# Strassen's seven products for the gate and up projections of a transformer layer on eight cores

## The chip, the cores and the metric

One Trainium2 chip (trn2). All 8 cores run the same program, each on one sequence of the batch. The metric is the device time in microseconds of the slowest core, the median of several runs.

## The reference, cut to what matters

One layer, per core S = 4096 tokens of width 1024. x1 = x + LN(attention(LN(x))), then out = x1 + LN(FFN(LN(x1))). The attention is block-sparse (blocks of 64 tokens, 16 heads): a sliding window of three blocks, the first and last block for all, and full attention for the first and last block. The feed-forward part, with integer weights in -127..127:

```
wg, wu, wd = w_gate / 127, w_up / 127, w_down / 127
gate = einsum('bsd,hd->bsh', x, wg)      # d = 1024, h = 3072
up   = einsum('bsd,hd->bsh', x, wu)
y    = einsum('bsh,dh->bsd', silu(gate) * up, wd)
```

## The kernel before, in words

Engines are programmed one by one; each runs its instructions in program order and waits on semaphores (`need`); `sig` counts an instruction's end. TensorE is TE or PE, VectorE DV or DVE, ScalarE AC or ACT, GpSimd PO or POOL, SyncE SY or SP. SP and POOL issue the DMAs, each queue in order.

**Attention.** After a start-up, the loop over 64 slots n = (chunk c of 512 tokens, head pair u) runs (lines 659 to 714). A slot has the scores of its pair (four units, exponentials by ACT at L430, masks by POOL at L458), the k projection of the next chunk, the q projection of the next slot, PV of the slot before, and one v projection of the next chunk. VectorE empties q (L344) and v (L381) and takes PV out of its one pair of banks (`to_attn`: reciprocal L470, multiply L472, and an add into gacc at L512, which is the token `ctx` that the next PV waits for). In chunks up to 5 the slots also normalise x and transpose xn by DMA for chunk c + 2. Chunk 7 has no k and v projections left, so its slots are short.

**The second normalisation** is cut into four steps per tile of 128 tokens (lines 530 to 558): `ln_b` statistics of the attention output, `ln_c` normalise it and add x, `ln_d` statistics of x1, `ln_e` normalise x1 to bf16 and transpose it by DMA into x2T. A tile's reciprocal root is a power on GpSimd (L177) between the statistics and the normalise step. Four tiles are done in chunks 3 to 6, one step per slot; the others one tile per six hidden groups in the feed-forward part. `ln_load` fetches the next tile into one attention buffer and one of two x buffers.

**Weights.** 72 DMAs from POOL cast the integer weights of gate, up and down to bf16 in DRAM during attention (L710); in chunk 7 and in the first feed-forward chunk they are loaded whole into SBUF, 6 MB each (L567).

**Feed-forward.** Eight chunks of 512 tokens. For each of 24 hidden groups of 128, `gate` does 8 matmuls (contraction 8 x 128) of 512 columns into one bank, `up` 8 into another; ACT takes silu of the gate bank (L807), VectorE multiplies the up bank by it into hsw (L821). Both have two banks, so PE is one group ahead. Then 4 tiles of 128 tokens of the down projection, 48 matmuls each (L871), with `y_tail`: statistics on VectorE, the normalisation on ACT in PSUM (L742), the residual add (L744), the store. The next chunk's gate banks are free while the last tiles are finished. At the join from attention, two gate groups stand ahead of the last PV, `pv(7, 7)` (lines 825 to 832):

```python
gate(0); silu(0); gate(1); silu(1)
pv(7, 7)
gate(2); up(0); up(1)
```

## Time and profile before

| | us |
|---|---|
| runs | 1518.69, 1518.79, 1531.49 |
| median | 1518.79 |
| profiled execution, span of the slowest core (core 0) | 1517.3 |
| spans of the eight cores in it | 1509.5 to 1517.3 |

The profile is of one execution, taken on its slowest core; its own time is given as the span from the first to the last instruction, 1.5 us below the median of the runs. PE is the matmul engine, PEld its weight loads, which run beside it. In a row of groups stand line, engine, operation, output <- inputs, shapes, count, then busy time and the mean of one. In a timeline row stand start, duration, engine, line and, in brackets, the idle time before it and what ended that.

### The profile page before, as it was taken

The numbers are of one execution on the slowest core, as the hardware profiler recorded it, in microseconds if no ns is written. First come the engines' busy times: TensorE is split into PE (matmuls) and PEld (weight loads), VectorE is DVE, ScalarE is ACT, GpSimd is POOL, SyncE is SP. The second block draws the span as 40 slices with busy tenths as digits, with TensorE's granted clock in tenths as the row PEclk, the third lists the DMA queues.
The fourth block names the chain that finished last, engine by engine and source line by source line (L and its number), as shares of the span: only waits on it lengthen the run. The fifth ranks groups of instructions, "written<-read, shape, count | busy, mean of one in ns | idle before, by whom it ended". The sixth has DMA issues, their size and how long they took to land.

```text
span 1517.3 us, 25840 instructions; the slowest of 8 cores (1509.5 to 1517.3 us)
## 1 busy us (share of the span) xinstructions
PE 1471.9 (97%) x9434; PEld 718.3 (47%) x9592; DVE 667.3 (44%) x1267; ACT 470.0 (31%) x602; POOL 254.5 (17%) x570
## 2 busy tenths in 40 slices
PE   5999999899999999999999999999999999999998
PEld 4455555455555544444444444444444444444444
DVE  5375455465644454254244344334525424533213
ACT  5476666566666611111011111111102101111111
POOL 2022232333323531110010010010001001000001
PEclk9999999999999999999999999999999999999999
DMA  8846788979956996233323332323413333312002
GB/s 258 241 116 109 140 154 159 162 159 180 143 124 106 295 301 198 84 110 70 98 90 98 91 115 70 94 97 98 110 71 92 82 105 105 97 49 97 1 1 98
DMA packets 131484, 184.68 MB, mean 122 GB/s; under 512 B 65696, under 2 KB 97440, under 8 KB 130208
## 3 DMA queue, kind: packets, MB, share of 16 engines
q1 hardware_dynamic: 114512, 112.22, 29.5%
q0 software_dynamic: 16560, 70.79, 18.4%
q8 instruction: 79, 1.29, 0.3%
q14 instruction: 45, 0.37, 0.1%
q10 hardware_dynamic: 288, 0.01, 0.0%
HBM read 136.85 MB, written 69.21 MB: 136 GB/s over the span
## 4 chain that ended last, share of the span: by engine, by line
PE 95%; DMA 3%; issue 1%; DVE 1%; ACT 0%; SPq 0%; POOL 0%; DVEq 0%; ACTq 0%; POOLq 0%
PE ps L800 22%; PE ps L815 22%; PE ps L871 21%; PE ps L304 14%; PE ps L372 7%; PE ps L424 4%; PE ps L494 2%; DMA xT<-xn 1%; PE ps L490 1%; PE ps L497 1%; DMA wst<-wk 1%; PE ps L758 1%; PE ps L327 1%; DMA xst<-x_in 1%; ACT xT L276 0%
## 5 line engine op out<-in xcount | busy, mean ns | idle before, releaser
L815 PE MATMUL ps<-x2T,wu_sb 128*128 128x512 bf16 x1505 | 359.7, 379 | 1.6
L800 PE MATMUL ps<-x2T,wg_sb 128*128 128x512 bf16 x1506 | 359.6, 379 | 1.7 <-issue 0.2
L871 PE MATMUL ps<-wd_sb,hsw 128*128 128x512 bf16 x1457 | 320.8, 379 | 1.6
L430 ACT ACTIVATE pb<-ps 128x1024 bf16<-128x1024 f32 (+1 forms) x256 | 244.7, 1008 | 161.2 <-PE ps L424 160.3
L807 ACT ACTIVATE sgb<-ps 128x512 bf16<-128x512 f32 x192 | 114.5, 597 | 509.6 <-PE ps L800 496.1
L821 DVE TENSOR_TENSOR hsw<-ps,sgb 128x512 bf16<-128x512 f32 x192 | 132.6, 691 | 306.4 <-PE ps L815 306.4
L815 PEld LDWEIGHTS ps<-x2T,wu_sb 128*128 128x128 bf16 x1536 | 150.2, 98 | 181.3 <-issue 0.3
L800 PEld LDWEIGHTS ps<-x2T,wg_sb 128*128 128x128 bf16 x1536 | 150.2, 98 | 180.8
L871 PEld LDWEIGHTS ps<-wd_sb,hsw 128*128 128x128 bf16 x1488 | 145.6, 98 | 175.6
L177 POOL TENSOR_TENSOR small<-small 128x1 f32<-128x1 f32 x127 | 74.3, 585 | 775.7 <-DVE small L175 775.7
L742 ACT ACTIVATE ps<-ps,small 128x1024 f32<-128x1024 f32 x31 | 36.5, 1177 | 326.3 <-DVE small L732 326.3
L304 PE MATMUL ps<-xT,wq_sb 128*128 128x512 bf16 x506 | 121.6, 381 | 1.0 <-issue 1.0
L458 POOL MEMSET pb<- 64x256 bf16 (+1 forms) x264 | 79.0, 299 | 242.9 <-ACT pb L430 223.4
L304 PE MATMUL ps<-xT,wk_sb 128*128 128x512 bf16 x431 | 102.6, 383 | 4.4 <-DMA xT<-xn 3.9
L172 DVE BATCH_NORM_STATS2 small<-ps 128x6 f32<-128x512 f32 x31 | 21.7, 699 | 188.3 <-PE ps L871 188.3
L344 DVE TENSOR_SCALAR qb<-ps,small 128x512 bf16<-128x512 f32 x64 | 47.9, 749 | 109.1 <-PE ps L304 109.1
L372 PE MATMUL ps<-wv_sb,xT 128*128 128x512 bf16 x356 | 84.2, 379 | 6.1 <-issue 5.7
L304 PEld LDWEIGHTS ps<-xT,wq_sb 128*128 128x128 bf16 x512 | 48.5, 98 | 59.9 <-issue 4.5
L381 DVE TENSOR_TENSOR v_sb<-ps,bv_rep 128x512 bf16<-128x512 f32 x66 | 45.8, 694 | 68.0 <-PE ps L372 68.0
L304 PEld LDWEIGHTS ps<-xT,wk_sb 128*128 128x128 bf16 x432 | 38.5, 98 | 54.8 <-issue 15.9
L494 PE MATMUL ps<-v_sb,pb 128*128 128x65 bf16 x992 | 61.5, 193 | 0.0
L490 PE MATMUL ps<-v_sb,pb 128*128 128x65 bf16 x496 | 58.5, 194 | 1.1 <-DVE gacc L512 1.0
(85 smaller groups left out, 1076.8 us busy)
## 6 DMA issues: line engine op xcount, KB each, us to landing
xx<-x_in SPq DMA_DIRECT2D x34, 512.0 KB, 5.5
attn<-attn_d SPq DMA_DIRECT2D x32, 512.0 KB, 4.2
x_d<-xx POOLq DMA_DIRECT2D x32, 512.0 KB, 6.7
x1r<-x_d SPq DMA_DIRECT2D x31, 512.0 KB, 3.3
out<-x1r POOLq DMA_DIRECT2D x31, 512.0 KB, 2.9
xst<-x_in SPq DMA_DIRECT2D x29, 512.0 KB, 7.4
...
```

The source lines that it names most:

```text
L177: return PO.sig(po.tensor_tensor(sc_(k, 1), sc_(k, 0), mhalf, ALU.pow))
L304: mm = te.matmul(bank, w_sb[:, u * 1024 + dc * 128:u * 1024 + (dc + 1) * 128], xT_sl(c, dc, 0, 512), start=(dc == 0), stop=(dc == 7))
L372: mm = te.matmul(bank, tokens, wv_sb[:, n * 4096 + dc * 512:n * 4096 + (dc + 1) * 512], start=(dc == 0), stop=(dc == 7))
L430: s_free[buf] = tok["p", c, u, i] = AC.sig(ac.activation(p_unit(c, u, i)[:, :, lo:hi], sp.rearrange("p (h e) -> p h e", h=2)[:, :, lo:hi], ...
L458: tok["m", c, u] = PO.sig(po.memset(out, 0.0))
L490: te.matmul(o, p_unit(c, u, 1)[:, h, j * 128:(j + 1) * 128], v_tile(0, u, h), start=True, stop=False)
L494: mm = te.matmul(o, p_unit(c, u, unit)[:, h, w:w + 128], v_tile(4 * c + k, u, h), start=False, stop=(k == j + 1))
L800: mm = te.matmul(gp[:, p2], wg_sb[:, hc * 1024 + dc * 128:hc * 1024 + (dc + 1) * 128], xTn[:, dc * 512:(dc + 1) * 512], start=(dc == 0), s ...
L807: tok["sg", g] = AC.sig(ac.activation(sgb[:, p2], gp[:, p2], AF.Silu, scale=DQ))
L815: mm = te.matmul(upp[:, p2], wu_sb[:, hc * 1024 + dc * 128:hc * 1024 + (dc + 1) * 128], xTn[:, dc * 512:(dc + 1) * 512], start=(dc == 0), ...
L821: tok["hu", g] = DV.sig(dv.tensor_tensor(hsw[:, hc * 512:(hc + 1) * 512], upp[:, p2], sgb[:, p2], ALU.mult))
L871: mm = te.matmul(ys[:, half * 512:(half + 1) * 512], hsw[:, hc * 512 + tt * 128:hc * 512 + (tt + 1) * 128], wd_sb[:, hc * DM + half * 512: ...
```

## The change: seven products over blocks of 1024 tokens

Tokens are taken in NB = 4 blocks of 1024. For gate and for up, the 24 hidden groups are paired (hc, hc + 12), which gives NG = 12 pairs; one step kk is one pair of one projection, 24 steps a block (NK), 96 in all. A step is a 2 x 2 block product (hidden halves x contraction halves, contraction halves x token halves) by Strassen's seven products, each 4 matmuls of 512 columns: 28 in place of 32.

- The combined weights (two plain quarters, two differences, three sums, 7 x 512 columns) are made once, in attention: `prep_load` casts two hidden groups into SBUF (POOL's queue), `prep_sums` makes three operations on VectorE, `prep_store` writes them to w7_d in DRAM (SP's queue). In the feed-forward part `ring_load` streams one step's 128 x 3584 bf16 per step into a ring of four, on SP's queue, for each block again.
- The combined activations of a block are made by `b_sums` on VectorE.
- Four banks per step, a, b, c, d, alternating between two sets. `p1`: products 4 and 5 into a and b; ACT copies a to SBUF, VectorE writes their difference into c. `p2`: product 2 is accumulated on a, 3 on b, 1 on c; ACT copies a, VectorE makes f, and e into d; a and b are finished. `p3`: products 7 on c and 6 on d. `use` is silu (ACT) for gate steps and the multiply (VectorE) for up steps. The order on PE is p1(k), p3(k-1), p2(k). `bits` runs four plain matmuls once, so that the banks c and d accumulate.
- The normalisation has seven steps per tile instead of four; eight tiles are done in slots 46 to 59, four steps a slot, the others in the feed-forward loop, four per two steps kk, the rest in the down tiles.
- Down weights are loaded by casting DMAs straight into SBUF in block 1; the down projection has 8 tiles per block, first one half of the columns, then the other; hidden groups 11 and 23 last.

```diff
-    wgb_d = nc.dram_tensor("wgb_d", [NHC, 128, 1024], BF16, kind="Internal").ap()
...
+    w7_d = nc.dram_tensor("w7_d", [2 * NG, 128, 7 * 512], BF16, kind="Internal").ap()
...
+    ln_steps = (ln_b0, ln_b1, ln_c0, ln_c1, ln_d0, ln_d1, ln_e)
...
+    def prep_load(p):
+        PO.need(tok.get(("wr", p - 2)), tok["wq", 4], tok["wq", 5])
+        tok["wx", p] = d_wx[p % 2].sig(po.dma_start(
+            wx_at(p), (wuT_d if p % 2 else wgT_d)[p // 2]))
+    def prep_sums(p):
+        x, y = wx_at(p), wy_at(p)
+        DV.need(tok["wx", p], tok.get(("wy", p - 2)))
+        dv.tensor_tensor(y[:, 0:1024], x[:, 0:1024], x[:, 1024:2048], ALU.add)
+        t = DV.sig(dv.tensor_tensor(y[:, 1024:1536], x[:, 512:1024], x[:, 1024:1536], ALU.add))
+        DV.need(t)
+        xo = x.rearrange("p (q e) -> p q e", e=512)
+        tok["sums", p] = DV.sig(dv.tensor_tensor(
+            xo[:, 0:4:3, :], xo[:, 0:4:3, :], xo[:, 1:3, :], ALU.subtract))
+    def prep_store(p):
+        SY.need(tok["sums", p])
+        tok["wr", p] = d_wr[p % 2].sig(sy.dma_start(w7_d[p][:, 0:2048], wx_at(p)))
+        tok["wy", p] = d_wy[p % 2].sig(sy.dma_start(w7_d[p][:, 2048:3584], wy_at(p)))
...
+    def ring_load(kk):
+        SY.need(tok.get(("p3", kk - 4)))
+        if kk < 2:
+            SY.need(tok["qmm", 6])
+        elif kk < 4:
+            for p in range(NK):
+                SY.need(tok["wr", p], tok["wy", p])
+        tok["ring", kk] = d_ring[kk % 4].sig(sy.dma_start(ring[kk % 4][:], w7_d[kk % NK]))
...
+    def b_sums(n):
+        DV.need(*(tok["x2T", 8 * n + j] for j in range(8)))
+        if n:
+            DV.need(tok["p3", NK * n - 1])
+        else:
+            DV.need(tok["k", 7, 7], tok["vmm", NCH])
+        xq = xraw[:].rearrange("p (q e) -> p q e", e=2048)
+        def out(i, w):
+            return bs[:, B_AT[i]:B_AT[i] + w * 2048].rearrange("p (q e) -> p q e", e=2048)
+        tok["b43", n] = DV.sig(dv.tensor_tensor(out(4, 2), xq[:, 1:3, :], xq[:, 0:4:3, :],
+                                                ALU.subtract))
+        tok["b25", n] = DV.sig(dv.tensor_copy(out(2, 2), xq[:, 0:4:3, :]))
+        dv.tensor_tensor(out(1, 1), xq[:, 0:1, :], xq[:, 3:4, :], ALU.add)
+        tok["bs", n] = DV.sig(dv.tensor_tensor(out(6, 2), xq[:, 0:2, :], xq[:, 2:4, :], ALU.add))
...
-        for w, wb in casts[max(n - 8, 0) * 3 // 2:max(n - 7, 0) * 3 // 2]:
-            tok["cast"] = d_pc.sig(po.dma_start(wb, w))
...
+        if n >= 6 and n % 2 == 0 and (n - 6) // 2 < NK:
+            prep_load((n - 6) // 2)
+        if n >= 8 and n % 2 == 0 and (n - 8) // 2 < NK:
+            prep_sums((n - 8) // 2)
+            prep_store((n - 8) // 2)
+        if n == LN_AT - 2:
+            ln_load(0)
+        for s in range(max(n - LN_AT, 0) * 4, max(n - LN_AT + 1, 0) * 4):
+            if s < 56:
+                ln_steps[s % 7](s // 7)
+        if n == 61:
+            ring_load(0)
+            ring_load(1)
+        if n == 62:
+            ring_load(2)
+            ring_load(3)
...
+    def product(kk, i, bank, start):
+        w, o, b = ring[kk % 4], W_AT[i], B_AT[i]
+        for dc in range(4):
+            mm = te.matmul(bank, w[:, o + dc * 128:o + (dc + 1) * 128],
+                           bs[:, b + dc * 512:b + (dc + 1) * 512],
+                           start=(start and dc == 0), stop=(dc == 3), skip_group_check=True)
+        return TE.sig(mm)
...
+    def p1(kk):
+        a, b, c, d = four(kk)
+        n = kk // NK
+        TE.need(tok["ring", kk], tok["b43", n], tok.get(("a", kk - 2)))
+        if n and kk % NK < 2:
+            TE.need(tok["yf", 8 * n - 4], tok["yf", 8 * n - 3])
+        t = product(kk, 4, a, True)
+        TE.need(tok["b25", n], tok.get(("b", kk - 2)))
+        t2 = product(kk, 5, b, True)
+        AC.need(t, tok.get(("f", kk - 2)), tok["pv", 7, 7])
+        tok["s4", kk] = AC.sig(ac.activation(s_at(kk), a, AF.Identity))
+        DV.need(t2, tok["s4", kk], tok.get(("c", kk - 2)))
+        if kk < 2:
+            DV.need(tok["bits", kk])
+        tok["d", kk] = DV.sig(dv.tensor_tensor(c, s_at(kk), b, ALU.subtract))
...
+    def p2(kk):
+        a, b, c, d = four(kk)
+        n = kk // NK
+        TE.need(tok["s4", kk], tok["b25", n])
+        t2 = product(kk, 2, a, False)
+        TE.need(tok["d", kk])
+        t3 = product(kk, 3, b, False)
+        TE.need(tok["bs", n])
+        t1 = product(kk, 1, c, False)
+        AC.need(t2, tok["d", kk])
+        t21 = AC.sig(ac.activation(s_at(kk), a, AF.Identity))
+        DV.need(t21, t3, tok.get(("e", kk - 1)))
+        tok["f", kk] = t_f = DV.sig(dv.tensor_tensor(sbuf_f[:], b, s_at(kk), ALU.subtract))
+        DV.need(t_f, t1, tok.get(("dd", kk - 2)))
+        tok["e", kk] = DV.sig(dv.tensor_tensor(d, c, sbuf_f[:], ALU.add))
+        tok["a", kk] = use(kk, 2, a, t21)
+        tok["b", kk] = use(kk, 1, b, t_f, t3)
+    def p3(kk):
+        a, b, c, d = four(kk)
+        TE.need(tok["e", kk])
+        t7 = product(kk, 7, c, False)
+        tok["p3", kk] = t6 = product(kk, 6, d, False)
+        tok["c", kk] = use(kk, 0, c, t7)
+        tok["dd", kk] = use(kk, 3, d, t6)
+        if kk + 4 < NB * NK:
+            ring_load(kk + 4)
...
+    def bits(kk):
+        c, d = four(kk)[2:4]
+        te.matmul(c, ident[:], bs[:, 0:512], start=True, stop=True)
+        tok["bits", kk] = TE.sig(te.matmul(d, ident[:], bs[:, 0:512], start=True, stop=True))
...
+    b_sums(0)
+    for n in range(NB):
+        k0, i0 = NK * n, 8 * n
+        if n + 1 < NB:
+            steps += [(f, i0 + 8 + j) for j in range(8) for f in ln_steps]
+            if n == 0:
+                ln_load(8)
+        if n == 0:
+            TE.need(*rot_free)
+            pv(7, 7)
+            TE.need(tok["ctx"], *s_free)
+            bits(0)
+            bits(1)
+        p1(k0)
+        p1(k0 + 1)
+        if n:
+            y_b(i0 - 1)
+            y_c(i0 - 1)
+        p2(k0)
+        p2(k0 + 1)
+        p3(k0)
+        for k in range(2, NK):
+            p1(k0 + k)
+            ln_step(2 if k % 2 else 0)
+            p3(k0 + k - 1)
+            ln_step(0 if k % 2 else 1)
+            p2(k0 + k)
+            ln_step(0 if k % 2 else 1)
+            if n == 0 and k == 2:
                 tile0_out()
-            i, step = 4 * (n + 1) + hc // 6, hc % 6
-            if n + 1 < NCH and 1 <= step < 5:
-                ln_steps[step - 1](i)
-                if step == 3 and i + 1 < NT:
-                    ln_load(i + 1)
-            if n == 0 and 2 <= hc < 6:
-                gate_up_load(hc + 6)
-            elif n == 0 and 6 <= hc < 18:
-                tok["wd", hc - 6] = ffn_load(hc - 6, wd_sb, wdb_d, d_wd)
-        for tt in range(4):
-            i = 4 * n + tt
-            ys = yp[:, (i % 2) * 1024:(i % 2 + 1) * 1024]
-            TE.need(tok.get(("yf", i - 2)), *s_free)
+                PO.need(tok["gdone"], tok["pv", 7, 7])
+            if n == 0 and 3 <= k < 15:
+                wd_load(k - 3)
...
+            if tt < 4:
+                g = NG * n + 11
+                TE.need(tok["a", k0 + NK - 2], tok["b", k0 + NK - 2],
+                        tok["a", k0 + NK - 1], tok["b", k0 + NK - 1])
...
+            if tt == 0:
+                down(i, 0, order_hc[:8], True, False)
+                p3(k0 + NK - 1)
+                tok["y0", i] = down(i, 0, order_hc[8:], False, True)
+            else:
+                if tt < 4:
+                    TE.need(tok["c", k0 + NK - 1], tok["dd", k0 + NK - 1])
+                tok["y0", i] = down(i, 0, order_hc, True, True)
+            tok["y", i] = down(i, 1, order_hc, True, True)
+            y_a(i)
+            if tt == 4 and n + 1 < NB:
+                while steps:
+                    ln_step(1)
+            elif tt < 4:
+                ln_step(2)
+            if tt < 7:
+                y_b(i)
+                if tt == 5 and n + 1 < NB:
+                    b_sums(n + 1)
+                y_c(i)
```

## Rows read from the trace of the kernel before

**Rows 1.** The profile page: busy time by engine, and the DMA total.

```profile
PE 1471.9 (97%) x9434; PEld 718.3 (47%) x9592; DVE 667.3 (44%) x1267; ACT 470.0 (31%) x602; POOL 254.5 (17%) x570
...
DMA packets 131484, 184.68 MB, mean 122 GB/s; under 512 B 65696, under 2 KB 97440, under 8 KB 130208
```

**Rows 2.** Timeline, first block: start us, us, engine, line, operation [idle before].

```profile
590.68 1.89 PE L815 MATMUL ps<-x2T,wu_sb 128*128 128x512 bf16 x8
...
594.13 1.89 PE L815 MATMUL ps<-x2T,wu_sb 128*128 128x512 bf16 x8
594.45 0.60 ACT L807 ACTIVATE sgb<-ps 128x512 bf16<-128x512 f32 x1 [2.86 <-PE ps L800]
...
596.13 0.69 DVE L821 TENSOR_TENSOR hsw<-ps,sgb 128x512 bf16<-128x512 f32 x1 [0.99 <-PE ps L815]
```

**Rows 3.** Groups by line and shape, VectorE: busy us, mean ns | idle before.

```profile
L821 DVE TENSOR_TENSOR hsw<-ps,sgb 128x512 bf16<-128x512 f32 x192 | 132.6, 691 | 306.4 <-PE ps L815 306.4
...
L539 DVE TENSOR_TENSOR xx<-xx,attn 128x1024 f32<-128x1024 f32 x32 | 39.2, 1226 | 3.3
...
L174 DVE BATCH_NORM_AGGREGATE small<-small 128x2 f32<-128x12 f32 x127 | 26.6, 210 | 13.9 <-DVE small L173 1.0
L180 DVE TENSOR_SCALAR attn<-attn,small 128x1024 f32<-128x1024 f32 x32 | 25.8, 805 | 1.5 <-DMA xx<-x_in 1.3 <-POOL small L177 0.2
...
L172 DVE BATCH_NORM_STATS2 small<-attn 128x6 f32<-128x512 f32 x33 | 22.6, 683 | 0.6 <-DMA attn<-attn_d 0.6
...
L229 DVE CAST wv_sb<-wst 128x1024 bf16<-128x1024 f32 x8 | 5.6, 694 | 14.0 <-DMA wst<-wv 14.0
L732 DVE SCALAR_TENSOR_TENSOR small<-small 128x1 f32<-128x1 f32 x32 | 5.1, 159 | 25.9 <-POOL small L177 25.9
...
L352 DVE COPY xTc<-xT 128x512 bf16<-128x512 bf16 x8 | 2.3, 283 | 0.0
...
L771 DVE TENSOR_SCALAR ps<-ps,small 128x512 f32<-128x512 f32 x1 | 0.8, 750 | 0.0
```

**Rows 4.** Timeline of VectorE, chunk 7 of attention, one slot and the next.

```profile
489.02 0.75 DVE L344 TENSOR_SCALAR qb<-ps,small 128x512 bf16<-128x512 f32 x1 [1.70 <-PE ps L304]
490.50 0.21 DVE L470 RECIPROCAL small<-ps 128x8 f32<-128x8 f32 x1 [0.73 <-PE ps L497]
...
493.39 0.75 DVE L344 TENSOR_SCALAR qb<-ps,small 128x512 bf16<-128x512 f32 x1 [1.69 <-PE ps L304]
```

**Rows 5.** Timeline, chunk 6 of attention: the q evacuation of two slots.

```profile
459.96 0.75 DVE L344 TENSOR_SCALAR qb<-ps,small 128x512 bf16<-128x512 f32 x1 [1.65 <-PE ps L304]
...
467.42 0.75 DVE L344 TENSOR_SCALAR qb<-ps,small 128x512 bf16<-128x512 f32 x1 [2.28 <-PE ps L304]
```

**Rows 6.** Timeline, the end of attention: the last two PV groups.

```profile
513.30 0.28 DVE L512 TENSOR_TENSOR gacc<-ps,gacc 128x130 f32<-128x130 f32 x1
...
513.84 0.19 PE L490 MATMUL ps<-v_sb,pb 128*128 128x65 bf16 x1 [1.04 <-DVE gacc L512]
...
516.06 0.28 DVE L512 TENSOR_TENSOR gacc<-ps,gacc 128x130 f32<-128x130 f32 x1
...
518.91 0.19 PE L490 MATMUL ps<-v_sb,pb 128*128 128x65 bf16 x1
```

**Rows 7.** Windows: stretch, length, busy us (x) of engines, PEclk, DMA share, GB/s.

```profile
294.00:296.00 2.00, 0.00 (x0) 0.00 (x0) 0.49 (x3) 1.66 (x2) 1.31 (x4) 1.00 1.04 79
296.00:298.00 2.00, 0.24 (x2) 0.15 (x3) 0.00 (x0) 0.00 (x0) 0.39 (x2) 1.00 1.74 273
298.00:300.00 2.00, 2.00 (x7) 0.78 (x6) 0.00 (x0) 0.00 (x0) 0.00 (x0) 0.59 0.60 98
300.00:304.00 4.00, 4.00 (x44) 2.15 (x44) 0.75 (x1) 0.69 (x1) 0.00 (x0) 0.78 0.55 154
```

**Rows 8.** Windows, feed-forward part: the first block, 30 us of the second.

```profile
520.00:602.00 82.00, 81.58 (x375) 37.13 (x380) 42.99 (x75) 13.13 (x22) 21.58 (x33) 1.00 0.86 267
650.00:680.00 30.00, 29.86 (x137) 13.62 (x139) 16.09 (x29) 5.08 (x9) 3.36 (x6) 1.00 0.35 96
```

More of the change, by code:

```diff
@@ L19 @@
 NHC = FF // 128
+NG = NHC // 2
+NB = 4
 QSCALE = 0.125
@@ L164, in build_nc @@
     rot, pc, psS = ps[:, 0:1024], ps[:, 1024:2048], ps[:, 2048:4096]
-    gp, upp, yp = ps[:, 0:1024], ps[:, 1024:2048], ps[:, 2048:4096]
+    banks = [ps[:, i * 512:(i + 1) * 512] for i in range(8)]
     tok = {}
@@ L655, in build_nc @@
     q_group(0, 0)
+    LN_AT = 46
     slots = [(c, u) for c in range(NCH) for u in range(NU)]
@@ new lines, in ln_step, with down @@
+    def ln_step(count):
+        for _ in range(count):
+            if steps:
+                f, i = steps.pop(0)
+                f(i)
+    def down(i, half, hcs, first, last):
+        out = ys_at(i)[half]
+        for hc in hcs:
+            if i % 8 == 0:
+                n = i // 8
+                g = NG * n + hc % 12
+                TE.need(*(tok["h", g, w] for w in range(4)), tok["wd", hc // 2])
+            mm = te.matmul(out, h_at(hc, i % 8), wd_at(hc)[:, half * 512:(half + 1) * 512],
+                           start=(first and hc == hcs[0]), stop=(last and hc == hcs[-1]))
+        return TE.sig(mm)
```

260 lines of the change are left out of this document (136 added, 124 removed).

## Prediction

> **What bounds the kernel now.** I read the page's busy table first [rows 1]: TensorE is busy for 97% of the span, VectorE for 44%, ScalarE for 31%. In the feed-forward part the timeline [rows 2] shows up groups of eight matmuls starting at 590.68 and 594.13, with a gate group between: 16 matmuls in 3.45 us, 0.216 us each, with no gap, and the window of the whole first block has PE busy for 81.58 of 82.00 us [rows 8]. So there matmul count is time. In attention the slots (one chunk, one head pair) repeat every 7.46 us up to chunk 6 [rows 5] and every 4.37 us in chunk 7 [rows 4].
>
> **What is removed.** Gate and up now take 8 x 24 x 2 x 8 = 3072 matmuls of 512 columns; after the change 4 blocks x 24 x 7 products x 4 = 2688. The down projection keeps its number. 384 x 0.216 = **-82.9 us**, if PE keeps its pace.
>
> **The chain inside one step kk** (28 matmuls, 6.05 us). From a step's start, products 4 and 5 end at 0.86 and 1.73, the preceding step's 7 and 6 at 2.59 and 3.46, this step's 2, 3, 1 at 4.32, 5.18, 6.05. An engine starts 0.27 us after PE's pace ends: the up group of 594.13 ends at 595.86, its multiply starts at 596.13 [rows 2]. PE starts 0.26 us after VectorE: gacc's add ends at 513.58, PV starts at 513.84 [rows 6]. The new operations read one PSUM bank of 512 columns; I price VectorE's at 0.69 (L821) [rows 3] and ScalarE's at 0.60 [rows 2]. Writing PSUM from VectorE is seen once, at 0.75 (L771) [rows 3]; that is the other end.
> The critical result is e, which product 7 and 6 need: it must be done by 6.05 + 1.73 - 0.26 = 7.52. Gate step: d from 2.0, the last step's two up multiplies to 4.42, one normalisation step of at most 1.23 (two of the small operations behind a half of the statistics, or the add L539) [rows 3] to 5.65, f to 6.34, e from 6.44 to 7.13. Up step, at its worst: a normalisation step (after e of the gate step) ends at 2.31, d to 3.00, two steps with GpSimd's power between them (0.68 + 0.21 + 0.16 + 0.81 + 0.81 = 2.67; the 0.81 is the idle time of L732, 25.9 us in 32 waits) to some 5.87, f to 6.56, e to 7.35. Both meet 7.52, the second barely. By busy time: ten operations of 0.69, four of seven normalisation steps (a tile is 4 x 0.68 + 2 x (0.21 + 0.16) + 2 x 0.81 + 1.23 = 6.3 us, so 3.6) and 0.4 of waits make 10.9 of 12.1 us per two steps: VectorE becomes 90% busy, not the bound. I take **+3 us** (0.03 per step) of 0 to 29 (0.3 per step).
>
> **The ring of weights.** Each step loads 128 x 3584 x 2 B = 0.918 MB, 152 GB/s at 6.05 us, three issues ahead: from the end of product 6 at 3.46 of the next step to the use three steps on, 14.7 us. The normalisation's own traffic is about 96 GB/s (650 to 680) [rows 8], together 248. In 520 to 602 the core moved 267 GB/s and PE stayed full [rows 8]. Cost 0.
>
> **Ends of blocks.** The first down tile uses banks that the last two steps leave, and PE waits for the last up step's second multiply with nothing else to do. In that step f starts at 5.45 at best, e at 6.32, the two multiplies end at 7.70 and 8.39, PE goes on at 8.65, 2.6 us after 6.05: four times, **+10.4**. Before, gate and up of the next group filled such waits. After the one long stall, from 294 to 298 (PE busy for 0.00 and 0.24 of 2 us, 3.8 idle), the granted clock read 0.59 over 2 us and 0.78 over 4 [rows 7], that is 3.4 us at the 1.2 GHz level, or 1.7 us lost. 2.6 us is nearer to that stall than to none; I charge 1.7 to each: **+6.8** (0 to 6.8). The starts of blocks 2 to 4 I cost at nothing: sixteen matmuls of products 4 and 5 (3.46 us) cover the last tile's statistics, and its normalisation is through before e.
>
> **The combined activations.** b_sums makes 14,336 columns of bf16: three two-source sums of 10,240 and a copy of 4,096. A two-source sum of bf16 in SBUF is in no row. Above it stands the f32 sum L539, 1.226 us for 1024; below it the bf16 copy L352, 0.283 for 512 [rows 3]. I take the cast L229, 0.694 for 1024, since it moves 6 bytes per element (4 in, 2 out) as the sum does (2 + 2 in, 2 out), against 12 and 4. So 6.9 + 2.3 = 9.2 us (7.9 to 14.5). For blocks 2 to 4 this lies under two down tiles of 48 x 0.216 = 10.4 us. At the first block it does not: VectorE is free of PV(7,6) at 516.34 [rows 6], sums until 525.5, only then takes PV(7,7) (0.21 + 0.69 + 0.28 and waits) until 526.8, and PE, whose next instruction waits for that, resumes at 527.1. PV(7,7) starts at 518.91 as before and takes some 1.2 (the one at 513.84 was read from about 515.1), until 520.1. Before, PE went on there, and had two gate groups (3.45) placed ahead of it. Cost 7.0 + 3.45 + four seeding matmuls 0.86 = **+11.3** (10.0 to 16.6), and **+1.7** of clock.
> The Trainium skill, VectorE: DVE Perf Modes (The perf-mode tier table), has a two-source operation on 16-bit operands in SBUF handle two elements a cycle, 1224 ns for 2048; no row before shows one. By that, as an estimate, b_sums takes 7.0 us and the forecast would be 2 us lower.
>
> **What moves in attention.** The weight sums (2,560 columns a time, 24 times, every second slot from 8 to 54) cost 1.73 us by the same cast (1.4 to 3.06). The normalisation of four tiles, one step per slot in chunks 3 to 6, becomes eight tiles at four steps per slot in slots 46 to 59. Slots 8 to 45: VectorE has 2.62 us of its own per slot (0.75, 0.21, 0.69, 0.28, 0.69) [rows 3 to 5], the layer norms of x under 2, and 0.87 of sums on average, below 7.46: nothing. Slots 46 to 54: 2.62 + 3.6 + 0.69 (six waits of 0.81 for GpSimd in seven slots) + 0.87 = 7.78 against 7.46: 9 x 0.32 = **+2.9** (up to 8.8). Slots 56 to 59, chunk 7: 1.93 + 3.6 + 0.69 = 6.22 against 4.37 [rows 4]: 4 x 1.85 = **+7.4**. There VectorE is the bound, since the next scores wait for its q. The loads of these steps follow one another through one buffer and lie behind the weight stores on SP's queue: **+2** (0 to 10). In place of 72 casts between DRAM tensors POOL issues 24 loads that cast, 512 KB of result each, and SP 48 stores more; the transposes of xn run behind those. The stall of rows 7 stands before a k group, whose one late input can be such a transpose, 3.8 + 1.7 us; I leave it as it is (it may go or come twice, -5.5 to +5.5).
> Small things: tile 0's output moves to three pieces behind step 2, one activation table load: **+1.5**. The weight loads wd are 24 casting loads under 143 us of block 1: nothing.
>
> **Sum.** -82.9 + 3 + 10.4 + 6.8 + 11.3 + 1.7 + 2.9 + 7.4 + 2 + 1.5 = -35.9. The span 1517.3 becomes 1481.4. The median of the runs shown, 1518.79, is 1.5 above the span; so 1483 us, 2.4% faster.
>
> **Rivals.**
> (1) e comes late: VectorE's writes to PSUM take 0.75 or its normalisation steps wait for loads, so that each step loses 0.3 us at product 7: 96 x 0.3 = 29 in place of 3, 1509 us. For it: the margin of 0.17 us in the worst up step. Against: most up steps have 0.8 us more.
> (2) The other side: the ring starves. p1 waits for its 0.918 MB when a core gets less than 152 GB/s for it; the gain left, 35.9 us over 96 steps, is gone at 6.42 us a step, 143 GB/s. At the mean that the core moved over the whole run, 122 GB/s (184.68 MB in 1517 us), a step lasts 7.52 us: 1483 + 96 x 1.47 = 1624. For it: 86% of the DMA engines' time at 267 GB/s, with all eight cores reading at once. Against: that very window, in which PE lost 0.4 us.
> (3) Two-source bf16 sums run at the f32 pace: 5.9 more in slots 46 to 54, 5.3 more at the first block, 1494.
> (4) Clean joints: the clock stays up in the bubbles (-8.5), e is never late (-3), loads hide (-2), no stall on a transpose (-5.5): 1464.
>
> **Chances.** Forecast 0.55 (1470 to 1500), (1) 0.20, (2) 0.07, (3) 0.12, (4) 0.06. A measurement here can tell 1%, 15 us: faster means below 1503.6. The forecast, (3), (4) and 0.3 of (1) lie below: 0.79. (2) and the far end of (1) are slower by over 1%: 0.08. Rest 0.13. The range 1457 to 1516 runs from case (4) with the sums at the copy's pace to past case (1), and leaves out (2) and its neighbourhood and a little below.
>
> **What would show it.** Right: in the gate and up windows PE busy over 98% and a step pitch of 6.05 to 6.1; one PE wait of 2 to 3 us on VectorE's multiply before each first down tile, with a clock of 0.5 behind it; one of about 7 us before block 1 that ends with gacc; slots 56 to 59 near 6.2 us. VectorE at about 10.9 of 12.1 us per two steps. Wrong: PE waits on e in most steps, on ring landings at all, b_sums of 14 us, or chunk 7 at 4.4 us a slot.

## The result, and the profile after

| | us |
|---|---|
| before, beside it on the same chip, 12 runs | 1519.39 median |
| after, 12 runs | 1512.81 median |
| ratio after / before | 0.9948, 95% interval 0.9931 to 0.9966 |
| profiled execution after, span of the slowest core (core 6) | 1510.3 |
| spans of the eight cores in it | 1497.3 to 1510.3 |

The change gains 0.5%, where 2.4% were forecast. (In some runs the clock of one die's cores was lower and the time longer; the ratios leave these runs out, where they lift a median below by more than 2 us the lowest run stands for it, and e7's row in the table is of cores 0 to 3, which kept theirs.)

The page after, its busy times, DMA total and the chain that ended last:

```profile
PE 1425.5 (94%) x9212; PEld 685.6 (45%) x9212; DVE 923.4 (61%) x1676; ACT 592.1 (39%) x825; POOL 229.3 (15%) x510
...
DMA packets 151798, 275.97 MB, mean 183 GB/s; under 512 B 67056, under 2 KB 99056, under 8 KB 151664
...
PE 85%; DMA 6%; DVE 5%; issue 2%; POOL 0%; ACT 0%; SPq 0%; DVEq 0%; POOLq 0%; ACTq 0%
```

Against [rows 1], PE has 97% of the span and now 94%, and of the matmul time that was to go (82.9 us) 46.4 shows as less busy time; part of the rest is matmuls at the lower clock. The bytes grew by half (184.68 to 275.97 MB), and DMA stands in the chain with 6%. Which transfers, PE's waits say (core 6: us in all, times, longest):

```profile
PE ps L918 <- DMA ring<-w_d: 21.0, 4, 7.7
PE ps L431 <- DVE small L477: 14.4, 9, 3.0
...
PE ps L1021 <- DVE hsw L959: 8.7, 4, 2.2
PE ps L995 <- DVE gacc L520: 4.5, 1, 4.5
...
PE ps L497 <- DVE bs L651: 3.1, 1, 3.1
```

The first is new steps waiting for their ring landing (9.7 to 21.0 us on the eight cores), which the prediction named as a sign that it is wrong. The second is attention's scores waiting for their q, which VectorE copies out late; the view names L477, the reciprocal right behind that copy, but the scores start 0.15 us after the copy (L351) ends, here as in the eight longest of these nine waits on core 6:

```profile
515.65 0.73 DVE L351 TENSOR_SCALAR qb<-ps,small 128x512 bf16<-128x512 f32 x1
516.53 0.39 PE L431 MATMUL ps<-qb,kg 64*128 64x512 bf16 x2 [1.60 <-DVE small L477]
```

The third is the four bubbles at the blocks' ends, the last two are the joint.

To place the differences I cut each core's trace at five instructions: slot 45's and slot 62's running-sum add, the first matmul of step 0's `p2`, block 1's first down matmul, the end. Medians over the cores, of every kernel run here:

| kernel | to slot 45 | slots 45 to 62 | joint, 62 to p2 | block 1, p2 to down | rest | span |
|---|---|---|---|---|---|---|
| before | 404.3 | 106.5 | | | | 1512.0 |
| after | 403.1 | 133.4 | 15.0 | 163.9 | 788.0 | 1504.5 |
| e1, no wd loads | 404.0 | 132.4 | 15.1 | 144.8 | 788.5 | 1483.6 |
| e2, casts early | 427.3 | 132.3 | 14.9 | 145.0 | 788.2 | 1510.1 |
| e8, casts spread | 404.1 | 148.7 | 14.9 | 149.2 | 787.6 | 1504.1 |
| e3, wd paced | 403.1 | 132.6 | 15.1 | 152.6 | 786.9 | 1490.6 |
| e4, 2nd buffer | 403.8 | 128.1 | 15.3 | 165.6 | 788.3 | 1502.4 |
| e5, sums by slot 45 | 403.8 | 117.1 | 14.6 | 164.2 | 787.2 | 1490.6 |
| e10, five sums out | 403.4 | 134.6 | 15.0 | 164.3 | 787.2 | 1508.8 |
| e11, stores on POOL | 403.2 | 124.3 | 14.7 | 165.8 | 787.3 | 1496.9 |
| e6, down early | 403.5 | 132.5 | 15.0 | 164.6 | 774.9 | 1491.8 |
| e7, b_sums early | 402.9 | 136.4 | 12.1 | 169.1 | 787.6 | 1507.2 |
| e9, new joint | 403.7 | 137.9 | 8.5 | 170.5 | 786.9 | 1508.4 |
| c2, four edits | 404.1 | 119.8 | 9.0 | 152.4 | 775.2 | 1461.8 |
| c3, c2 + 8 casts | 407.3 | 118.6 | 9.2 | 144.2 | 775.3 | 1459.0 |
| c4, c2 + 8 casts late | 403.7 | 129.4 | 7.6 | 149.0 | 775.2 | 1465.3 |

After against before, two places lose more than forecast: slots 45 to 62 (26.9 us, forecast 2.9 + 7.4 + 2 = 12.3) and block 1 (169.1 us from first product to first down matmul, 145.6 to 145.7 in blocks 2 to 4).

**Block 1.** The windows of its middle (core 6: length, busy us of PE, PEld, DVE, ACT, POOL, PEclk, DMA share, GB/s):

```profile
600.00:620.00 20.00, 13.23 (x56) 5.70 (x56) 9.06 (x17) 4.78 (x8) 2.38 (x5) 0.83 0.96 252
620.00:640.00 20.00, 15.92 (x62) 6.51 (x61) 10.85 (x18) 4.78 (x8) 4.66 (x10) 0.83 1.07 240
640.00:660.00 20.00, 20.00 (x94) 9.11 (x93) 16.76 (x28) 7.76 (x13) 3.81 (x7) 1.00 1.05 238
660.00:680.00 20.00, 12.72 (x52) 5.23 (x50) 8.83 (x16) 4.53 (x8) 0.56 (x1) 0.83 1.09 277
```

[Rows 8] showed 267 GB/s at a DMA share of 0.86. Here the share is 0.96 to 1.09 at 238 to 277 GB/s: the same bytes a second now fill the engines. The DMA view of block 1, 560 to 720 us (queues: packets, MB, share of 16 engines; then issues with their median us to landing):

```profile
q1 hardware_dynamic: 11217, 28.47, 62.0%
q0 software_dynamic: 4320, 9.44, 32.3%
...
ring<-w_d SPq DMA_DIRECT2D x23, 896.0 KB, 10.2
...
wd_a<-wdT POOLq DMA_DIRECT2D x10, 256.0 KB, 15.0
...
xraw<-xn SPq DMA_TRANSPOSE x6, 15.2
```

POOL's queue (q0), with the 24 casting loads of the down weights and six stores of x1, moves a quarter of the bytes in a third of the engines' time. (The bytes of a cast are counted as its bf16 result; it reads int32, twice as many.)

**The end of a block**, timeline of block 2's (start, us, [idle before]):

```profile
950.57 0.69 DVE L976 TENSOR_TENSOR sbuf_f<-ps,sbuf_s 128x512 f32<-128x512 f32 x1 [0.93 <-PE ps L918]
951.44 0.70 DVE L978 TENSOR_TENSOR ps<-ps,sbuf_f 128x512 f32<-128x512 f32 x1 [0.17 <-PE ps L918]
952.05 1.28 DVE L959 TENSOR_TENSOR hsw<-ps,sgb 128x512 bf16<-128x512 f32 x2
...
953.47 2.94 PE L1021 MATMUL ps<-wd_a,hsw 128*128 128x512 bf16 x8 [2.14 <-DVE hsw L959]
```

f, e, the two multiplies, then the first down tile, 2.14 us late: link by link what the prediction wrote from [rows 2, 3]. The eight matmuls behind the bubble take 2.94 us where the same eight take 1.89 at the end of block 1, behind a bubble as long:

```profile
723.24 1.89 PE L1021 MATMUL ps<-wd_a,hsw 128*128 128x512 bf16 x8 [2.25 <-DVE hsw L959]
```

So the bubble does not always cost the clock: the granted clock fell to the 1.2 GHz level behind 25 of the 32 bubbles (eight cores, four blocks), and what decides it is not shown. The windows of block 2's end (columns as above) have the granted clock at 0.63 there, near the 1.2 GHz level, as [rows 7] had behind its stall:

```profile
951.00:953.40 2.40, 0.33 (x2) 0.00 (x0) 2.15 (x4) 0.00 (x0) 0.00 (x0) 1.00 1.05 273
953.40:956.20 2.80, 2.73 (x8) 1.01 (x9) 0.00 (x0) 0.00 (x0) 0.00 (x0) 0.63 0.35 146
956.20:960.00 3.80, 3.80 (x16) 1.65 (x15) 1.38 (x2) 0.00 (x0) 0.00 (x0) 0.82 0.00 0
```

**The joint.** VectorE's timeline:

```profile
537.35 2.28 DVE L651 TENSOR_TENSOR bs<-xraw 128x4096 bf16<-128x4096 bf16 x1
539.55 1.22 DVE L653 COPY bs<-xraw 128x4096 bf16<-128x4096 bf16 x1
540.69 1.22 DVE L654 TENSOR_TENSOR bs<-xraw 128x2048 bf16<-128x2048 bf16 x1
541.82 2.29 DVE L655 TENSOR_TENSOR bs<-xraw 128x4096 bf16<-128x4096 bf16 x1
...
544.94 0.28 DVE L520 TENSOR_TENSOR gacc<-ps,gacc 128x130 f32<-128x130 f32 x1
550.82 0.70 DVE L944 TENSOR_TENSOR ps<-sbuf_s,ps 128x512 f32<-128x512 f32 x1 [5.60 <-PE ps L918]
```

The sums take 7.0 us and not the 9.2 of the forecast. 2048 two-source columns take 1.22 us, as the Trainium skill, VectorE: DVE Perf Modes (The perf-mode tier table), has it. On GpSimd the masks of the last PV end at 539.59 us, when the first sum ends (539.63), so that this PV, which starts at 539.74, was late by its masks too.

**Slots 46 to 54.** One tile's load, timeline of VectorE and of SP's queue in core 6:

```profile
442.53 0.33 SPq L619 DMA_DIRECT2D w_d<-wx  x1
442.91 1.22 SPq L620 DMA_DIRECT2D w_d<-wy  x1
443.71 1.22 DVE L565 TENSOR_TENSOR xx<-xx,attn 128x1024 f32<-128x1024 f32 x1 [0.52 <-DVE attn L187]
...
445.07 0.32 SPq L534 DMA_DIRECT2D attn<-attn_d  x1
...
449.22 0.81 DVE L187 TENSOR_SCALAR xn<-xx,small 128x1024 bf16<-128x1024 f32 x1
453.97 0.69 DVE L541 BATCH_NORM_STATS2 small<-attn 128x6 f32<-128x512 f32 x1 [3.94 <-DMA attn<-attn_d]
```

The add L565 frees the one attention buffer, the next load goes out at once (445.07), behind 0.9 MB of weight stores on the same queue, and VectorE stands 3.94 us for it, with q and PV of that slot queued behind. Over slots 46 to 62 these waits add up to 8.8 to 15.2 us on the eight cores, median 9.7.

### The profile page after: what moved, and what is told of

Read it like the earlier page. It is cut to its first block, busy times and chain, and to the rows that moved or that the text cites. A ratio compares the mean times of both kernels' runs of the same rounds, so it can differ in the third digit from the quotient of the medians.

```text
span 1510.3 us, 26732 instructions; the slowest of 8 cores (1497.3 to 1510.3 us)
## 1 busy us (share of the span) xinstructions
PE 1425.5 (94%) x9212; PEld 685.6 (45%) x9212; DVE 923.4 (61%) x1676; ACT 592.1 (39%) x825; POOL 229.3 (15%) x510
## 2 busy tenths in 40 slices
DMA packets 151798, 275.97 MB, mean 183 GB/s; under 512 B 67056, under 2 KB 99056, under 8 KB 151664
## 3 DMA queue, kind: packets, MB, share of 16 engines
q0 software_dynamic: 15984, 51.91, 14.7%
## 4 chain that ended last, share of the span: by engine, by line
PE 85%; DMA 6%; DVE 5%; issue 2%; POOL 0%; ACT 0%; SPq 0%; DVEq 0%; POOLq 0%; ACTq 0%
PE ps L918 36%; PE ps L1021 22%; PE ps L311 12%; PE ps L379 7%; DMA ring<-w_d 4%; PE ps L431 4%; DMA attn<-attn_d 2%; PE ps L501 2%; PE ps L334 1%; PE ps L497 1%; PE ps L504 1%; PE ps L878 1%; DVE xx L565 1%; DMA xst<-x_in 0%; DVE small L543 0%
## 5 line engine op out<-in xcount | busy, mean ns | idle before, releaser
L918 PE MATMUL ps<-bs,ring 128*128 128x512 bf16 x2688 | 592.3, 383 | 21.9 <-DMA ring<-w_d 21.0
L918 PEld LDWEIGHTS ps<-bs,ring 128*128 128x128 bf16 x2688 | 265.0, 99 | 349.4 <-issue 41.1
L1021 PE MATMUL ps<-wd_a,hsw 128*128 128x512 bf16 x620 | 147.8, 385 | 8.7 <-DVE hsw L959 8.7
L1021 PE MATMUL ps<-wd_b,hsw 128*128 128x512 bf16 x496 | 127.3, 379 | 0.0
L940 ACT ACTIVATE sbuf_s<-ps 128x512 f32<-128x512 f32 x96 | 57.3, 597 | 148.3 <-PE ps L918 146.8
L974 ACT ACTIVATE sbuf_s<-ps 128x512 f32<-128x512 f32 x96 | 57.3, 597 | 147.5 <-PE ps L918 136.7
L976 DVE TENSOR_TENSOR sbuf_f<-ps,sbuf_s 128x512 f32<-128x512 f32 x96 | 66.3, 691 | 74.3 <-PE ps L918 70.3
L1021 PE MATMUL ps<-wd_c,hsw 128*128 128x512 bf16 x372 | 100.5, 379 | 0.0
L1021 PEld LDWEIGHTS ps<-wd_a,hsw 128*128 128x128 bf16 x620 | 60.9, 99 | 84.3 <-issue 13.3
L944 DVE TENSOR_TENSOR ps<-sbuf_s,ps 128x512 f32<-128x512 f32 x96 | 66.4, 692 | 53.4 <-PE ps L918 52.1
L351 DVE TENSOR_SCALAR qb<-ps,small 128x512 bf16<-128x512 f32 x64 | 47.8, 747 | 59.3 <-PE ps L311 59.3
L978 DVE TENSOR_TENSOR ps<-ps,sbuf_f 128x512 f32<-128x512 f32 x96 | 67.2, 700 | 18.4 <-DVE sbuf_f L976 13.2
```

The lines of the kernel that those rows point to most:

```text
L918: mm = te.matmul(bank, w[:, o + dc * 128:o + (dc + 1) * 128], bs[:, b + dc * 512:b + (dc + 1) * 512], start=(start and dc == 0), stop=(dc ...
L944: tok["d", kk] = DV.sig(dv.tensor_tensor(c, s_at(kk), b, ALU.subtract))
L976: tok["f", kk] = t_f = DV.sig(dv.tensor_tensor(sbuf_f[:], b, s_at(kk), ALU.subtract))
L978: tok["e", kk] = DV.sig(dv.tensor_tensor(d, c, sbuf_f[:], ALU.add))
L1021: mm = te.matmul(out, h_at(hc, i % 8), wd_at(hc)[:, half * 512:(half + 1) * 512], start=(first and hc == hcs[0]), stop=(last and hc == hcs ...
```

## Experiments

Theories: block 1 loses to the casting loads of the down weights on the DMA engines; slots 46 to 54 lose to loads that come late, or rivals: to VectorE's own work; the ends of blocks cost a bubble and the clock behind it; the joint is the sums ahead of the last PV. Ratios are to the kernel before, run beside each on the same chip.

**e1, no loads of the down weights** (all but the first two hidden groups' weights are left out; each group uses one of these two).

```diff
...
-                wd_load(k - 3)
+                if k == 3:
+                    wd_load(0)
+                tok["wd", k - 3] = tok["wd", 0]
```

> This kernel leaves out 22 of the 24 loads of down weights in block 1 (all hidden groups use the first two groups' weights). Theory A: the casting loads fill the DMA engines in block 1, and the ring comes late by that. Then PE's waits on the ring (21.0 us on core 6, 10 to 18 on the others) fall below 3 us, block 1 from its first product to its first down matmul goes from 163 to 176 us to about 148 (blocks 2 to 4 take 146), and the time from 1513 to about 1490. Theory B: block 1 is late for a reason of its own (tile 0's output on VectorE, transposes that hold SP's queue, the table load): then the waits stay and the time moves by less than 4 us.

Measured 1491.05 us (2 runs), ratio 0.9803 (0.9776 to 0.9830); block 1 falls by 19.1 us and no ring wait is left among core 6's PE waits. The DMA view of its block 1:

```profile
q1 hardware_dynamic: 12349, 31.73, 64.5%
q0 software_dynamic: 1440, 4.72, 8.4%
...
ring<-w_d SPq DMA_DIRECT2D x23, 896.0 KB, 6.7
```

Ring and normalisation at full pace use 73% of the engines; a ring load lands in 6.7 us, not 10.2. In the changed kernel's trace the casts are the 3072 packets of 2048 B on q0, and these take 43.7 us of all 16 engines for 6.3 MB: 27% of the 160 us, 1.8 us a load.

**e2, cast once in attention**: down weights cast into DRAM in slots 7 to 30, loaded as bf16 in block 1.

```diff
...
+        if 7 <= n < 31:
+            tok["cast"] = d_pc.sig(po.dma_start(wdb_d[n - 7], wdT_d[n - 7]))
...
-            tok["wd", i] = d_wd[i].sig(po.dma_start(wd_at(hc), wdT_d[hc]))
+            tok["wd", i] = d_wd[i].sig(po.dma_start(wd_at(hc), wdb_d[hc]))
```

> The down weights are cast to bf16 in DRAM in slots 7 to 30 of attention (as the kernel before did), and block 1 loads the bf16. Theory A with the cast as the cost: as without the loads, block 1 about 150 us, ring waits below 4 us, time about 1492, with 0 to 3 us of it lost to the casts in attention. Theory A with the bytes as the cost (any 6 MB beside the ring is too much): half of the waits stay, time about 1502. Theory B: no change, 1510 to 1516.

Lowest run 1515.57 us, median of those in the ratio 1528.3, ratio 1.0044 (1.0010 to 1.0079): slower than before. Yet block 1 is 145.0, as with the loads gone. Its DMA view (same bytes on q0):

```profile
q0 software_dynamic: 2784, 9.44, 17.4%
...
ring<-w_d SPq DMA_DIRECT2D x25, 896.0 KB, 9.0
```

So the casting load costs more than the bf16 load of the same result: 9.44 MB take 32.3% of the engines with it, 17.4% without. The six stores of x1 in both take some 7.6 us, so the 24 loads take 27% with the cast and some 12.5% (20 us) without. Whether it is the cast or the int32 source, twice the bytes to read, no run parts. In attention the same casts, beside the loads and stores of the weight sums, fill the engines (share 1.10), and VectorE, which takes the sums in order, stands for a weight load, PE behind it:

```profile
200.00:250.00 50.00, 45.03 (x458) 23.88 (x457) 27.58 (x57) 29.56 (x38) 15.27 (x39) 1.00 1.10 222
300.00:350.00 50.00, 33.14 (x309) 16.79 (x306) 17.63 (x38) 18.36 (x21) 8.11 (x22) 0.80 0.95 152
```

```profile
DVE wy L611 <- DMA wx<-wuT: 19.3, 3, 17.5
```

**e8, the same at half the rate** (one in every second slot, 7 to 53; the edit is shown against e2).

```diff
-        if 7 <= n < 31:
+        if n % 2 and 7 <= n < 55:
```

> As e2 (the down weights cast to bf16 in DRAM in attention, loaded as bf16 in block 1), but one cast in every second slot, 7 to 53, where e2 had one in each of slots 7 to 30. In e2 block 1 did fall to 150.2 us, yet slots 17 to 45 took 233 us for 217, with DMA shares of 1.02 to 1.10 from 150 to 300 us and VectorE held by weight loads that came late. Theory R, the rate: at half the rate the DMA engines keep room (0.84 + 0.1 in these windows), slots stay at 7.5 us, block 1 at 150: 1512 - 19 = about 1493. Rival W: a cast in attention costs as much as one in block 1, whatever its place (24 of them some 20 us): slots 17 to 54 lose 15 us or more and the kernel stays above 1505.

The lowest of five runs is 1515.33 us, the profiled span 1514.3. Up to slot 45 the loss is gone (404.1), so the rate does matter there. But slots 45 to 62, which had no room, grow by 15.3 and pay back what block 1 gains. Four of the 24 casts stand there, on POOL's queue, and VectorE's waits for the attention output, which SP loads, go from 9.7 to 23.9 us (medians over the cores). Neither theory as put: a cast costs nothing where engines have room, and where they don't some 4 us, more than its engine time of 1.8.

**e3, the casting loads spread** over steps 3 to 22.

```diff
...
-            if n == 0 and 3 <= k < 15:
-                wd_load(k - 3)
+            if n == 0 and 3 <= k < 23:
+                for hc in range(NHC):
+                    if 3 + hc * 20 // 24 == k:
+                        wd_load(hc)
```

> The 24 casting loads of the down weights are spread over steps 3 to 22 of block 1, about one per step, where the changed kernel issues two in each of steps 3 to 14. Leaving them out took block 1 (first product to first down matmul, median of the cores) from 169.1 to 150.1 us. Theory B, the burst: what hurts is that two 256 KB casts stand in the DMA rings at once ahead of a step's weights; at one per 7 us the ring's four buffers ride over each, block 1 falls to 150 to 155 us and the kernel to about 1495. Rival V, the work: a casting load costs the DMA engines its time wherever in block 1 it stands, and the windows there are already full (share 0.96 to 1.09); block 1 stays at 163 us or more, the kernel within 4 us of the changed kernel's 1512.

Measured 1499.74 us, 0.9870 (0.9853 to 0.9887). Block 1 loses 11.3 of the 19.1 us. So most of it was that two casts a step ask for more than the engines have for a while, not that they ask for too much over the whole block; the rest stays.

**e4, a second attention buffer**, so that a tile's load goes out two tiles ahead.

```diff
...
+    def attn_at(i):
+        return attn_b[:] if i < 8 and i % 2 else attn[:]
...
+        if i + 2 < 8:
+            attn_load(i + 2)
```

> A second buffer for the attention tile in slots 46 to 59, so that the load of tile i+2 is issued when tile i is added, not one tile ahead. Theory C: VectorE's waits for these loads (9 to 17 us on the eight cores) are what slots 46 to 62 take beyond the sum of their work; they fall below 2 us, the stretch from the gacc add of slot 45 to that of slot 62 goes from 129 to 139 us (106.5 in the kernel before) to about 122, and the time from 1513 to about 1502. Theory D: VectorE's own operations and the half clock bound these slots; the waits go, but the stretch and the time move by less than 4 us.

Measured 1509.62 us, 0.9929 (0.9909 to 0.9949). The stretch falls by 5.3 us; VectorE's wait for the attention output falls from 9.5 to 1.2 us (core 6), and PE's for VectorE from 14.4 to 11.3. The waits went, as theory C has it, but half of its 11 us came: they were not all that made these slots long.

**e5, all weight sums by slot 45**, loads and stores with them.

```diff
-        if n >= 8 and n % 2 == 0 and (n - 8) // 2 < NK:
-            prep_sums((n - 8) // 2)
-            prep_store((n - 8) // 2)
+        for p in range(NK):
+            if n == 6 + p * 37 // 23:
+                prep_load(p)
+            if n == 8 + p * 37 // 23:
+                prep_sums(p)
+                prep_store(p)
```

> The 24 sets of weight sums are done in slots 8 to 45 (about two in three slots) in place of 8 to 54, so that none falls beside the normalisation steps of slots 46 to 59. The stretch from the running-sum add of slot 45 to that of slot 62 takes 133 us in the changed kernel, where the kernel before has 106. Theory O, order on VectorE: a slot of 46 to 54 is bound by what stands in VectorE's queue ahead of q and PV; five sets of 1.8 us less take 8 to 10 us off that stretch, and slots 8 to 45, where VectorE has room, keep 7.5 us: about 1503. Rival L, loads: the stretch is long because the steps wait for their tiles (9 to 17 us of waits for the attention output); it stays within 3 us of 133, and the denser weight loads cost slots 8 to 45 up to 10 us: 1511 to 1520.

Measured 1498.45 us, 0.9858 (0.9838 to 0.9877). The stretch falls by 16.3 us, twice what the order on VectorE was to give, and slots up to 45 pay 0.7. Sums, loads and stores all left these slots, so the next two runs part them.

**e10, five sums left out**, their loads and stores kept (gate and up of these groups get weights without the sums).

```diff
+        if p >= 19:
+            tok["sums", p] = tok["wx", p]
+            return
```

> Leaves out of the computation the VectorE sums of the last five of the 24 weight sets (those of slots 46 to 54); their loads and their stores to DRAM stay where the changed kernel has them, so that the gate and up results of these hidden groups are not the reference's. In e5 the stretch from slot 45 to slot 62 fell from 133.4 to 117.1 us when sums, loads and stores all went ahead of slot 46. Theory O, VectorE's queue: the 9 us of sums are what held the slots; the stretch falls by 8 us or more, to 125 or less (about 1500). Theory S, SP's queue: the weight stores, ahead of the loads of the attention output on that queue, and waiting for sums, held them; with the stores still there the stretch falls by 4 us or less, to 129 or more (1508 or more).

Measured: lowest run 1512.47 us, 0.9968 (0.9943 to 0.9992), stretch 134.6: no gain at all from 9 us less of VectorE. The time went into the wait for the load (core 6, 403 to 527 us, the longest; the median of the cores is 14.8, for 9.7 in the changed kernel):

```profile
DVE small L541 <- DMA attn<-attn_d: 25.0, 7, 8.6
```

**e11, the last five stores on POOL's queue**, one slot later.

```diff
...
-        SY.need(tok["sums", p])
+        q, Q = (po, PO) if p >= 19 else (sy, SY)
+        Q.need(tok["sums", p])
...
-            prep_store((n - 8) // 2)
+            if n < 46:
+                prep_store((n - 8) // 2)
+        if n >= 47 and n % 2 and (n - 9) // 2 < NK:
+            prep_store((n - 9) // 2)
```

> The stores of the last five weight sets (0.9 MB each, slots 46 to 54) go from SP's queue to POOL's, one slot later; loads, sums and all else stay. With the sums left out (e10) the stretch from slot 45 to 62 did not move (134.6 us for 133.4), with sums, loads and stores all gone ahead (e5) it took 117.1. Theory S1, the queue: the stores stand in front of the normalisation's loads on SP's queue; off it, those land sooner and the stretch falls to 126 us or less (about 1503). Theory S2, the DMA engines: they are busy in these windows (share 0.81 to 1.15 until 480 us), whichever queue the bytes come from; the stretch stays within 4 us of 133 (1508 to 1516).

Measured 1505.81 us, 0.9909 (0.9886 to 0.9931); stretch 124.3. The same bytes from another queue, a slot later, take 9.1 of the 16.3 us away, and most of the wait is gone (core 6; the median of the cores is 2.7):

```profile
DVE small L541 <- DMA attn<-attn_d: 2.2, 3, 1.1
```

It is the stores ahead of the loads on SP's queue first; that they also leave a slot later was not parted from it. The 7.2 us between e11 and e5 are the sums and the bytes that remain; which of the two, was not parted.

**e6, the first down tile waits only for bank a of the last gate step** until it needs bank a of the last up step.

```diff
-                TE.need(tok["a", k0 + NK - 2], tok["b", k0 + NK - 2],
-                        tok["a", k0 + NK - 1], tok["b", k0 + NK - 1])
+                TE.need(tok["a", k0 + NK - 2])
+                if tt:
+                    TE.need(tok["b", k0 + NK - 2], tok["b", k0 + NK - 1])
...
                 tok["y0", i] = down(i, 0, order_hc[8:], False, True)
+                TE.need(tok["a", k0 + NK - 1])
```

> The first down tile waits for the bank that it writes first (the last gate step's a, long read) and not for the last up step's multiplies; 8 matmuls and product 7 and 6 of the last step then run before the rest is needed. Theory E: the four bubbles of 2.3 us and the half clock behind each (1.7 us, clock 0.61 to 0.69 after 953 on core 6) both go: time 1513 to about 1497. Theory F: the wait moves on to e of the last step or to the second half of tile 0: the bubbles shrink below 1 us each but stay, and 4 to 9 us are gained; a clock that falls without a bubble would leave 1.7 each.

Measured 1497.57 us, 0.9851 (0.9823 to 0.9880). From the first product of blocks 2 to 4 to the first down matmul 145.7 us become 143.3 to 143.5, and from there to the next block 86.3 become 84.6. PE's timeline at the end of block 2 has no gap, and its matmuls keep the pace of the higher level:

```profile
946.77 1.46 PE L918 MATMUL ps<-bs,ring 128*128 128x512 bf16 x6
948.07 0.59 PE L1021 MATMUL ps<-wd_a,hsw 128*128 128x512 bf16 x2
948.50 1.67 PE L1021 MATMUL ps<-wd_b,hsw 128*128 128x512 bf16 x7
```

**e7, combined activations in slots 61 to 63.**

```diff
...
+        if n >= 61:
+            b_sums(0, n - 61)
```

> The combined activations of block 1 are made in three parts in slots 61, 62 and 63, where the changed kernel makes them after the last slot, ahead of taking out the last PV. From the running-sum add of slot 62 to the first product is 9.9 us on every core in the changed kernel. Theory J, the joint: VectorE has 2.4 us free in each of these slots, so the gap falls to 3 to 4 us, slots 61 and 62 grow by 2 us at most: 1512 - 5 to 7 = 1505 to 1507. Rival K: the transposes of the last tiles land only after slot 61, so VectorE waits for them in the slot and the chain of slots gets what the joint loses: 1510 to 1514.

Its lowest run is 1511.89 us, 0.9954 (0.9930 to 0.9978): no gain. The joint falls by 2.9 us only: with the sums gone the last PV still waits for its exponentials and masks (3.1 us on POOL in the waits of core 1), and nothing stands ahead of it on PE.

**e9, e7 and the first step's products ahead of the last PV**, ring loads from slot 57.

```diff
...
             TE.need(*rot_free)
+            p1_pe(0)
             pv(7, 7)
...
```

> As e7 (combined activations in slots 61 to 63), and besides the first step's products 4 and 5 stand ahead of the last PV on TensorE, as the two gate groups did in the kernel before, with the first two ring loads issued in slot 57. In e7 the gap from slot 62's add to the first product fell only from 9.9 to 7.4 us: what was left is the last PV waiting for its exponentials and masks, then the add, then the seeding matmuls. Theory P, the order on TensorE: with 1.7 us of work ahead of that PV and the sums gone, the second step's products start 6 to 8 us earlier: about 1503 to 1506. Rival N: the ring's first landing or the sums come too late for it, TensorE waits there instead, and the time stays that of e7, within 3 us of 1512.

Measured 1511.55 us, 0.9946 (0.9931 to 0.9961), the changed kernel's own ratio. The joint falls by 6.5 us as expected, and block 1 takes 6.6 longer: while its loads set its end, an earlier start is hidden. (In c2, where the loads are paced, block 1 does not grow beside e3's.) Slots 45 to 62 take 4.5 more; why is open.

**c2, four edits together** (e3, e5, e6, e9).

> The four edits together: paced casting loads (e3, 11 us in block 1), weight sums done by slot 45 (e5, 16 us), the early first down tile (e6, 15 us less its span's chance: bubbles of 2.3 and 1.7 us four times, 13), the new joint (e9, 7). If the costs stand one after another on TensorE's path, as the theories say, they add: 1512 - 11 - 16 - 13 - 7 = 1465. If one hides another, above all a block 1 that starts with the ring already behind, 1475 or more.

Measured 1470.69 us (4 runs), ratio to before 0.9673 (0.9657 to 0.9689): 3.3% faster than the kernel before. Of the 47 us that the four were to give, 42 came: the costs stood one after another on TensorE's path, and little hid behind anything else. Its page:

```profile
span 1468.5 us, 26580 instructions; the slowest of 8 cores (1455.9 to 1468.5 us)
...
PE 1397.2 (95%) x9062; PEld 682.2 (46%) x9212; DVE 922.4 (63%) x1676; ACT 592.3 (40%) x825; POOL 232.1 (16%) x510
```

**c3 and c4, eight of the 24 casts in attention**, in slots 9 to 37 or in 47 to 61.

```diff
+        if n % 4 == 1 and 9 <= n < 41:
+            hc = (n - 9) // 4 * 3 + 1
+            tok["cast"] = d_pc.sig(po.dma_start(wdb_d[hc], wdT_d[hc]))
```

> As c2, but every third of the 24 down weight loads is cast in DRAM in attention (one in four slots, 9 to 37) and loaded as bf16. e3 left block 1 at 157.8 us, 150 without the casting loads. If the casting work itself is what is left, a third less of it takes 2 to 3 us more: 1462. If attention's slots have no room for casts beside the denser weight loads, as in e2, slots 8 to 45 lose more than that: 1468 or more.

> As c3, but its eight casts between DRAM tensors stand in every second slot from 47 to 61, where c2's DMA share is 0.44 to 0.80, in place of one in four slots from 9 to 37, where c3 lost 3 us (median of the cores, up to 14) before slot 45. If these windows have the room that the shares show, block 1 keeps c3's 154 us, slots up to 45 c2's time, and the kernel comes to about 1462. If the normalisation's loads wait for the casts instead, slots 46 to 62 lose what block 1 gains: 1468 or more.

c3: 1470.36 us, 0.9676 (0.9635 to 0.9717); c4: 1471.38 us, 0.9684 (0.9664 to 0.9704); neither is better than c2. Block 1 falls to 144.2 and 149.0 from 152.4; c3 gives 3.2 back before slot 45 (up to 15 on core 5, on which the kernel then ends), c4 9.6 in slots 45 to 62.

## Why the prediction was right or wrong

- **Matmuls, -82.9 us: right.** Blocks 2 to 4 take 145.6 to 145.9 us from first product to first down matmul on nearly all cores (medians 145.6 to 145.7). 24 steps of 6.05, less the last `p3` (1.73), plus the bubble (2.14) are 145.6.
- **The chain inside a step, +3 of 0 to 29: right, and rival (1) false.** That sum leaves nothing for a late e. VectorE's write to PSUM, forecast between 0.69 and 0.75, measured 0.70 (L978). VectorE is busy for 98.87 of 120 us there (core 6, 1050 to 1170), 82% for the 90% of the forecast.
- **Ends of blocks, +10.4 and +6.8: right, the clock not each time.** Bubbles of 2.14 to 2.25 for 2.6, and 1.7 us of clock behind 25 of the 32, where each was charged with it; e6 took both away.
- **The joint, +11.3 and 1.7: right in sum, half wrong in reason.** First product 9.9 us after slot 62's add against -0.6 before, 10.5, with the last PV's 0.8 us on PE now inside it; the 16 products up to step 0's `p2` then take 5.1 us for 3.46, 1.7 of clock. But the sums took 7.0 instead of 9.2, and taking them away (e7) returned 2.9: the last PV was late by itself, and what the kernel before had was work ahead of it on PE. Rival (3), f32 pace, is false.
- **Slots 56 to 59, +7.4: right.** Medians of 5.9 to 6.6 us for 6.22, 25.3 for 17.5 in all, and the scores wait for q as written: +7.8.
- **"The weight loads wd are 24 casting loads under 143 us of block 1: nothing", and with it "Cost 0" for the ring: wrong, 19.1 us.** The ring was set against bytes a second (248 of 267 GB/s), and the casting loads were not in that sum. They take 1.8 us of all 16 engines each, over twice a bf16 load of the same result. With 73% of the engines in use without them (e1), 4.4 us of a step of 6.05, two casts a step (3.6 us) overfill the engines, and the ring, three issues ahead, does not outlast it. This is the place and mechanism of rival (2), at a seventh of its price (96 steps of 1.47, 141 us): it was weighed for the whole run and not for the one block with other traffic.
- **"The loads of these steps ... lie behind the weight stores on SP's queue: +2 (0 to 10)": the step that the second loss comes from.** Together with "+2.9" for slots 46 to 54 it measured 26.9 - 7.8 = 19.1, for 4.9. The prediction named the right queue and the one buffer and mis-sized what they cost together; leaving out the sums on VectorE, which it priced carefully, gained nothing while the stores stood there (e10). A load can leave only when the tile before is added, it lands late behind the stores, and VectorE, in order, hands its wait to q and PV of the slot. How the 19.1 us divide is shown in part only: ending the waits with a second buffer returns 5.3 (e4), taking the stores off SP's queue 9.1 (e11), taking sums, loads and stores out of these slots 16.3 (e5).
- **The stall on a transpose of xn, left as it was (-5.5 to 5.5): as put.** Slot 45 comes at 403.1 after, 404.3 before, so the moved DMA work cost nothing up to there.

In sum, by medians over cores: -35.9 forecast, -7.5 measured. The two wrong terms add 19.1 + 14.6 (26.9 for 12.3) = 33.7; the small terms that were set too high (the chain 3, the joint, the clock) return the other 5.
